# Cross-attention keys laid out one head to a row, exponentials summed by GpSimd, one divisor product per unit

### What does this kernel compute?

```python
# layer 0
scores = einsum('bhqd,bhkd->bhqk', hq, hk) / dk ** 0.5
mask = scores == 0.0
scores = where(mask, finfo(float32).min, scores)
attn_w = where(mask, 0.0, softmax(scores, axis=-1))
attn = einsum('bhqk,bhkd->bhqd', attn_w, hv)       # then heads joined, @ w_o
# layer 1
att = einsum('bhqd,bhkd->bhqk', qh, kh) / sqrt(DH)
att = softmax(where(mask[None, None], att, -inf), axis=-1)
out = einsum('bhqk,bhkd->bhqd', att, vh)           # then heads joined, @ wo.T
# whole
x = x + attn0(ln(x)); x = x + xattn0(ln(x)); x = x + int8_ffn(ln(x))
x = x + gla(ln(x));   x = x + xattn1(ln(x)); x = x + bitnet_ffn(ln(x))
```

### Which lines change?

The keys are padded from 154 to 156 and laid out in three tiles of 104 rows, 52 keys of one head and the same 52 of the other, so that a row belongs to the same head in all three tiles. GpSimd adds the three tiles of exponentials of a unit (four additions of 104 x 1024 elements), and one group of four products (`D`) of that sum by ones gives the divisor, in place of one group for each tile. `N` waits for `D`. The orders in `XA_BODY` are new, and the second layer has six tiles of exponentials in place of five. Sums are kept in memory of two weights of the gated stage, which are loaded in that stage.

```diff
-MT = (103, 103, 102)
+KEYS = 52
+ROWS = 2 * KEYS
+CTXP = 3 * KEYS
+PAIR = 3 * ROWS
...
+    v_mask, den = np.zeros((P, P)), np.zeros((P, 32))
+    par = np.arange(ROWS) // KEYS
+    v_mask[:ROWS] = par[:, None] == (np.arange(P) // DH % 2)[None, :]
+    den[:ROWS] = par[:, None] == (np.arange(32) // DH)[None, :]
+    sel = np.zeros((4, 32, ROWS))
+    for r in range(ROWS):
+        sel[:, r // KEYS, r] = -1
+        sel[:, 2 + r // KEYS, r] = -1
+    c["v_mask"] = v_mask
+    c["den_rows"] = den
...
-        "PE": "V0.1+1 M1.0+1 W0.0+0 W0.1+0 W0.2+0 M1.1+1 T1.2+0 P0.0+1 M1.2+1 M1.3+1 M1.4+1 W1.0+0 W1.1+0 W1.2+0 M1.5+1 Q0.0+2 T0.0+1 M1.6+1 "
-              "M1.7+1 O0.0+0 T0.1+1 M0.0+2 X0.0+3 P1.0+1 M0.1+2 M0.2+2 T0.2+1 V0.0+3 M0.3+2 M0.4+2 T1.0+1 M0.5+2 T1.1+1 M0.6+2 M0.7+2",
-        "ACT": "r0.0-1 N0.0+0 T1.2+0 P0.0+1 N1.0+0 Q0.0+2 T0.0+1 "
-               "T0.1+1 X0.0+3 P1.0+1 T0.2+1 T1.0+1 T1.1+1",
-        "DVE": "M1.1+2 N0.0+1 M1.2+2 M1.3+2 M1.4+2 M1.5+2 N1.0+1 x0.0+4 M1.6+2 M1.7+2 p1.0+2 O0.0+1 M0.0+3 "
-               "M0.1+3 M0.2+3 M0.3+3 M0.4+3 M0.5+3 V0.0+4 S0.0+1 M0.6+3 V0.1+3 M0.7+3 M1.0+3 p0.0+3",
+        "PE": "M0.0+1 X0.0+2 P1.0+0 M0.1+1 M0.2+1 T0.2+0 M0.3+1 M0.4+1 T1.0+0 M0.5+1 T1.1+0 M0.6+1 V0.0+2 M0.7+1 W0.0+0 W0.1+0 W0.2+0 M1.0+1 V0.1+1 D0.0+0 T1.2+0 "
+              "M1.1+1 Q0.0+2 P0.0+1 M1.2+1 M1.3+1 M1.4+1 W1.0+0 W1.1+0 W1.2+0 M1.5+1 D1.0+0 T0.0+1 M1.6+1 M1.7+1 O0.0+0 T0.1+1",
+        "ACT": "N1.0+1 T0.0+2 T0.1+2 X0.0+4 P1.0+2 T0.2+2 T1.0+2 T1.1+2 N0.0+2 T1.2+2 Q0.0+4 P0.0+3 r0.0+1",
+        "DVE": "M1.7-1 p1.0-1 O0.0-2 M0.0+0 M0.1+0 M0.2+0 M0.3+0 M0.4+0 M0.5+0 x0.0+2 S0.0-2 M0.6+0 M0.7+0 V0.1+0 M1.0+0 N0.0-1 p0.0+0 V0.0+2 M1.1+0 M1.2+0 M1.3+0 "
+               "M1.4+0 M1.5+0 N1.0-1 M1.6+0",
     },
     {
-        "PE": "P0.0-1 M1.5-1 M1.6-1 T0.0-1 M1.7-1 M0.0+0 M0.1+0 X0.0+1 M0.2+0 M0.3+0 O0.0-2 M0.4+0 V0.0+1 T0.1-1 T0.2-1 M0.5+0 M0.6+0 P1.0-1 "
-              "M0.7+0 T1.0-1 T1.1-1 T1.2-1 W0.0-1 W0.1-1 M1.0+0 M1.1+0 W0.2-1 W1.0-1 W1.1-1 V0.1+0 W1.2-1 M1.2+0 M1.3+0 Q0.0+1 M1.4+0",
-        "ACT": "T1.0+0 T1.1+0 T1.2+0 N0.0+0 r0.0-1 N1.0+0 Q0.0+2 "
-               "P0.0+1 T0.0+1 X0.0+3 T0.1+1 T0.2+1 P1.0+1",
-        "DVE": "x0.0+4 V0.1+2 p0.0+2 M1.2+2 N1.0+1 M1.3+2 M1.4+2 M1.5+2 M1.6+2 M1.7+2 M0.0+3 M0.1+3 M0.2+3 M0.3+3 p1.0+2 "
-               "O0.0+1 M0.4+3 S0.0+1 M0.5+3 M0.6+3 M0.7+3 T0.0+2 T0.2+2 V0.0+4 T1.0+2 T1.2+2 M1.0+3 N0.0+2 M1.1+3",
+        "PE": "P1.0-1 D1.0-2 T1.0-1 T1.1-1 M0.1+0 M0.2+0 X0.0+1 M0.3+0 M0.4+0 T1.2-1 M0.5+0 W0.0-1 W0.1-1 V0.0+1 W0.2-1 M0.6+0 M0.7+0 D0.0-1 O0.0-2 Q0.0+1 M1.0+0 "
+              "M1.1+0 P0.0+0 M1.2+0 M1.3+0 T0.0+0 M1.4+0 M1.5+0 M1.6+0 V0.1+1 M1.7+0 T0.1+0 T0.2+0 M0.0+1 W1.0-1 W1.1-1 W1.2-1",
+        "ACT": "P1.0+1 N1.0+0 T1.0+1 r0.0-1 T1.1+1 X0.0+3 T1.2+1 N0.0+1 Q0.0+3 P0.0+2 T0.0+2 T0.1+2 T0.2+2",
+        "DVE": "V0.0+3 M0.0+2 T0.2+1 S0.0-1 N1.0+0 T1.0+1 M0.1+2 M0.2+2 M0.3+2 M0.4+2 M0.5+2 T1.2+1 x0.0+4 M0.6+2 M0.7+2 N0.0+1 p0.0+2 O0.0+0 M1.0+2 M1.1+2 M1.2+2 "
+               "M1.3+2 M1.4+2 M1.5+2 V0.1+3 M1.6+2 M1.7+2 T0.0+2 p1.0+2",
...
-        w = [sb(f"w{j}", 4 * BLK) for j in range(5)]
+        w = [sb(f"w{j}", 4 * BLK) for j in range(5 if zero_mask else 6)]
+        ahead = len(w)
...
+        wsum = [R.t[n] for n in LATE] if zero_mask else [R.t["gWo"], mf[:, 0:2 * BLK]]
...
-                        junk[:, at * CTX:(at + 1) * CTX], ps[:, bank("M", m, u) + h // 2, off:off + CTX], mask,
+                        junk[:, at * CTXP:(at + 1) * CTXP].rearrange("p (j k) -> p j k", j=3), each(ps[:, bank("M", m, u) + h // 2, 0:PAIR])[:, :, h % 2, :], mask,
                         1.0, -3e38, ALU.add, ALU.max, mx[u % 2][:, m * 4 + h:m * 4 + h + 1])
...
+            for u in range(XA_UNITS):
+                tiles = [w[(u * 3 + n) % ahead][0:ROWS, :] for n in range(3)]
+                exponentials_ready(pool, u, 0)
+                exponentials_ready(pool, u, 1)
+                if u > 0:
+                    pool.wait_ge(d_done, u)
+                for h in range(2):
+                    ins = nc.gpsimd.tensor_tensor(wsum[h][0:ROWS, :], tiles[0][:, h * 2 * BLK:(h + 1) * 2 * BLK], tiles[1][:, h * 2 * BLK:(h + 1) * 2 * BLK], ALU.add)
+                ins.then_inc(wsum_own, 1)
+                pool.wait_ge(wsum_own, u + 1)
+                exponentials_ready(pool, u, 2)
+                for h in range(2):
+                    ins = nc.gpsimd.tensor_tensor(wsum[h][0:ROWS, :], wsum[h][0:ROWS, :], tiles[2][:, h * 2 * BLK:(h + 1) * 2 * BLK], ALU.add)
+                ins.then_inc(w_summed, 1)
...
-                    for part in range(2):
-                        for g in range(4):
-                            c = n * D + kk * P + 32 * g
-                            lhsT = vb[b][0:MT[n], c:c + 32] if part == 0 else W["den_rows"][0:MT[n], n * 32:(n + 1) * 32]
-                            ins = nc.tensor.matmul(ps[32 * g:32 * g + 32, bank(st, 0, u) + part, :], lhsT, w[(u * 3 + n) % 5][0:MT[n], g * BLK:(g + 1) * BLK],
-                                                   start=(n == 0), stop=(n == 2))
+                    for g in range(4):
+                        c = n * D + kk * P + 32 * g
+                        ins = nc.tensor.matmul(ps[32 * g:32 * g + 32, bank(st, 0, u), :], vb[b][0:ROWS, c:c + 32], w[(u * 3 + n) % ahead][0:ROWS, g * BLK:(g + 1) * BLK],
+                                               start=(n == 0), stop=(n == 2))
                     ins.then_inc(w_done, 1)
+                elif st == "D":
+                    pe.wait_ge(w_summed, u + 1)
+                    for g in range(4):
+                        ins = nc.tensor.matmul(ps[32 * g:32 * g + 32, bank("W", 0, u) + 1, :], W["den_rows"][0:ROWS, :], wsum[g // 2][0:ROWS, g % 2 * BLK:(g % 2 + 1) * BLK],
+                                               start=True, stop=True)
+                    ins.then_inc(d_done, 1)
...
-                        if u * 3 + n > 4:
-                            act.wait_ge(w_done, u * 3 + n - 4)
+                        if u * 3 + n >= ahead:
+                            act.wait_ge(w_done, u * 3 + n - ahead + 1)
+                            act.wait_ge(w_summed, (u * 3 + n - ahead) // 3 + 1)
...
-                    act.wait_ge(w_done, u * 3 + 3)
+                    act.wait_ge(d_done, u + 1)
...
+        @block.sync
+        def _(sp):
+            load_named(R, A, sp, LATE, R.s_g)
...
+            pool.wait_ge(R.s_g, 16 * len(LATE))
             nc.gpsimd.tensor_scalar(W["gWo"][:, :], W["gWo"][:, :], W["rms_w"][:, 0:1], None, ALU.mult).then_inc(wo_ready, 1)
...
-    c = np.concatenate([c, c], 2).reshape(B, KD, P, PAIR).transpose(2, 0, 1, 3)
+    c = np.concatenate([c, np.zeros((B, D, CTXP - CTX), c.dtype)], 2).reshape(B, D, 3, 1, KEYS)
+    c = np.concatenate([c, c], 3).reshape(B, KD, P, PAIR).transpose(2, 0, 1, 3)
```

More of the change, by code:

```diff
@@ L47 @@
 LENT = ("bw1", "bw2")
+LATE = ("gWv", "gWo")
 MIDDLE = ("x0_wq", "x0_wk", "x0_wv", "x0_wo")
@@ L818, in _ @@
             block_rstd(nc, R, act, logs_ready, 0, NB - 1)
-ROW0 = (0, MT[0], MT[0] + MT[1])
 XA_UNITS = NB * KD
@@ L844 @@
 XA_ROUND = (
-    (("N1.0.1", "y0"), ("S0.0.2", "z0"), ("S0.0.2", "y1"), ("S0.0.2", "z1"), ("S0.0.2", "y2"), ("S0.0.2", "z2")),
-    (("M1.0.3", "y0"), ("M1.6.3", "z0"), ("T1.0.3", "y1"), ("T1.0.3", "z1"), ("N0.0.3", "y2"), ("N1.0.3", "z2")),
+    (("O0.0.2", "y0"), ("O0.0.2", "z0"), ("S0.0.2", "y1"), ("S0.0.2", "z1"), ("S0.0.2", "y2"), ("N1.0.3", "z2")),
+    (("M0.4.3", "y0"), ("T1.0.3", "z0"), ("T1.2.3", "y1"), ("T1.2.3", "z1"), ("N1.0.3", "y2"), ("N1.0.3", "z2")),
 )
@@ L892, in xattn_stage @@
         kb = [[sb(f"kb{b}{kk}", PAIR) for kk in range(KD)] for b in range(B)]
+        each = lambda t: t.rearrange("p (j a k) -> p j a k", j=3, a=2)
         vb = [sb(f"vb{b}", 3 * D) for b in range(B)]
@@ L902, in xattn_stage @@
         else:
-            mb, mf, far = sb("mb", NT // B * PAIR, BF16), sb("mf", NT // B * CTX), sb("far", NT // B * CTX)
-            cap, cap_u = sb("cap", 2 * T, BF16), sb("cap_u", 2 * T, BF16)
+            mb, mf, far = sb("mb", NT // B * ROWS, BF16), sb("mf", NT // B * CTXP), sb("far", NT // B * CTXP)
+            cap, cap_u = [R.t[n][:, :].bitcast(BF16) for n in ("gWv", "gWg")]
+        wsum = [R.t[n] for n in LATE] if zero_mask else [R.t["gWo"], mf[:, 0:2 * BLK]]
         ps = ctx.enter_context(nc.psum_tensor(L + "ps", [P, 8, 512], F32))
@@ L918, in penalty, with penalty_rows @@
         def penalty(u, n, g):
+            return pen[u % 3][:, (n * 2 + g) * PAIR:(n * 2 + g + 1) * PAIR]
+        def penalty_rows(u, n, g, j):
             if zero_mask:
-                return pen[u % 3][:, (n * 2 + g) * PAIR:(n * 2 + g + 1) * PAIR]
+                return penalty(u, n, g)[:, j * ROWS:(j + 1) * ROWS]
             s = u // KD % (NB // B) * SUB + n // 2
-            return mb[:, s * PAIR:(s + 1) * PAIR]
+            return mb[:, s * ROWS:(s + 1) * ROWS]
         slot, reader = {}, []
@@ L928, in xattn_stage @@
```

(62 more changed lines are left out.)

11 lines of the change are left out of this document (5 added, 6 removed).

### What did one profiled run look like?

The page is one execution under the profiler, slowest core; times in us unless marked ns, Lnnn a source line. Parts: engine busy times, 40 slices in busy tenths (PEclk is TensorE's granted clock), DMA queues, the critical chain, the costliest instruction groups (busy, mean ns, idle before and its releaser), DMA issues. The chain is left out here.

```text
span 937.0 us, 18866 instructions
## 1 busy us (share of the span) xinstructions
PE 842.5 (90%) x6849; PEld 527.8 (56%) x6858; DVE 655.6 (70%) x2295; ACT 396.8 (42%) x780; POOL 51.3 (5%) x56
## 2 busy tenths in 40 slices
PE   3999997997799999972999999997999998899996
PEld 2666776884355444541547778785435344355665
DVE  6776775347886888839535546567887797878885
ACT  1444353222143434523674343442154443446777
POOL 2231221000000000000000000004000000000000
PEclk8899999999899999986899999999899998999999
DMA  9600002000000000000000000000000000000002
GB/s 334 214 2 2 2 3 91 1 0 1 1 2 1 2 1 2 1 1 0 1 1 2 1 2 1 1 2 1 1 2 1 1 2 1 1 1 1 1 24 68
DMA packets 11947, 18.21 MB, mean 19 GB/s; under 512 B 2640, under 2 KB 8400, under 8 KB 11472
## 3 DMA queue, kind: packets, MB, share of 16 engines
q1 hardware_dynamic: 11856, 17.00, 5.1%
HBM read 14.90 MB, written 2.10 MB: 18 GB/s over the span
## 5 line engine op out<-in xcount | busy, mean ns | idle before, releaser
L1186 ACT ACTIVATE xa_w<-xa_ps 103x1024 f32<-103x1024 f32 (+1 forms) x96 | 92.5, 1021 | 84.8 <-PE xa_ps L1132 65.1
L1101 PE MATMUL xa_ps<-xa_kb,xa_qt 32*128 32x308 f32 x512 | 78.6, 481 | 10.0 <-DVE xa_mx L968 5.2
L968 DVE CUSTOM_DVE_ANT_0 xa_junk<-xa_ps,xa_far 128x154 bf16<-128x154 f32 x256 | 63.5, 312 | 17.2 <-PE xa_ps L1101 17.1
L955 DVE TENSOR_SCALAR xa_pen<-xa_ps 128x616 bf16<-128x616 f32 x64 | 50.8, 794 | 25.5 <-PE xa_ps L1101 25.4
L968 DVE CUSTOM_DVE_ANT_0 xa_junk<-xa_ps,xa_pen 128x154 bf16<-128x154 f32 x256 | 66.0, 313 | 2.2
L1116 PE MATMUL xa_ps<-xa_qt,xa_kb 32*103 32x512 f32 (+1 forms) x384 | 57.7, 630 | 4.3 <-ACT xa_w L1186 2.7
L1101 PEld LDWEIGHTS xa_ps<-xa_kb,xa_qt 32*128 32x128 f32 x512 | 33.6, 188 | 46.6 <-issue 39.8
L1911 PE MATMUL bn_ps<-bn_hs,diag 128*128 128x512 f32 x112 | 53.2, 598 | 1.7 <-issue 1.7
L1146 PE MATMUL xa_ps<-xa_w,xa_vb 103*32 103x512 f32 (+1 forms) x384 | 50.6, 596 | 0.4
L1146 PE MATMUL xa_ps<-xa_w,w_den_rows 103*32 103x512 f32 (+1 forms) x384 | 50.2, 592 | 0.0
L968 DVE DVE_READ_ACCUMULATOR2_ANT xa_mx<- 128x1 f32 x512 | 42.0, 82 | 0.0
(11 more groups left out here) (285 smaller groups left out, 1741.7 us busy)
## 6 DMA issues: line engine op xcount, KB each, us to landing
x_res<-in_x SPq DMA_DIRECT2D x4, 512.0 KB, 5.4
w_bw<-in_bw SPq DMA_DIRECT2D x2, 1024.0 KB, 5.9
out_x<-x_res SPq DMA_DIRECT2D x4, 512.0 KB, 2.9
w_w<-in_w SPq DMA_DIRECT2D x2, 512.0 KB, 6.2
w_decay<-in_decay SPq DMA_DIRECT2D x1, 1024.0 KB, 8.0
w_ctx<-in_ctx SPq DMA_DIRECT2D x1, 616.0 KB, 9.2
w_x_wq<-in_x_wq SPq DMA_DIRECT2D x2, 256.0 KB, 7.7
w_x_wk<-in_x_wk SPq DMA_DIRECT2D x2, 256.0 KB, 7.7
```

The lines of the kernel that those rows point to most:

```text
L955: nc.vector.tensor_scalar(pen[u % 3][:, m * 2 * PAIR:(m + 1) * 2 * PAIR].rearrange("p (g k) -> p g k", g=2), ps[:, at:at + 2, 0:PAIR], 0.0 ...
L968: ins = nc.vector.tensor_tensor_reduce(junk[:, at * CTX:(at + 1) * CTX], ps[:, bank("M", m, u) + h // 2, off:off + CTX], mask, 1.0, -3e38, ...
L1101: ins = nc.tensor.matmul(ps[:, bank(st, n, u) + g, 0:PAIR], qt[i % 2][r, kk * BLK + s * P:kk * BLK + (s + 1) * P], kb[b][kk][r, :], start= ...
L1186: nc.scalar.activation(w[(u * 3 + n) % 5][0:MT[n], h * 2 * BLK:(h + 1) * 2 * BLK].rearrange("p (g n) -> p g n", g=2), ps[0:MT[n], at:at + ...
```

### How fast was the old version?

| | |
|---|---|
| time, median of 3 runs | 936.38 us (936.02 to 936.77) |
| profiled execution: its time, its span | 938.9 us, 937.0 us |
| TensorE matmul busy | 842.5 us, 90% |
| TensorE weight load busy | 527.8 us, 56% |
| VectorE busy | 655.6 us, 70% |
| ScalarE busy | 396.8 us, 42% |
| GpSimd busy | 51.3 us, 5% |
| mean granted clock of TensorE | 0.96 |

### What did the forecast say?

The prediction took TensorE to bound the kernel in the cross-attentions, with VectorE close behind. It summed 936.4 - 32 (less TensorE work) + 6 (VectorE waits) + 6 (stage ends) to 914.4 us, and predicted 914, 902 to 928 in 8 of 10 cases.

### Did it help?

Run time went up by 3.2%.

| | before | after |
|---|---|---|
| time, median of 4 runs | 936.20 us | 965.83 us (965.20 to 974.13) |
| ratio | | 1.0324 (95%: 1.0278 to 1.037) |
| profiled execution: span | 937.0 us | 964.2 us |
| first cross-attention, from its first to its last instruction | 203.4 us | 207.6 us |
| second cross-attention | 180.5 us | 205.2 us |

The change made the kernel 3.2% slower, where 914 us was forecast. The two cross-attentions lost 29 us; the other stages together gained about 2.

A forecast was written before the change was run, and what follows sets the result against it.

The forecast's parts named there:

- TensorE sets the pace, and less work for it reaches the end: Both cross-attentions: TensorE, busy 134.03 of 140 and 105.25 of 110 us, is the bound; net 32 us less work for it.
- The 256 products: Divisor products of the cross-attentions, cut from 384 to 128: 256 x 0.131 = 33.5 us leaves TensorE's path.
- The wider keys: Cross-attention score products go from 308 to 312 columns: about 1 us more of TensorE, and the rest about as much.
- VectorE keeps its work and is close behind; 6 us for that: Both cross-attentions: with TensorE's time shrunk, VectorE is busy for 89% and its waits show, 6 us lost in both together.
- The sums take 9.5 us of some 22 and so fit in: Steady part of the cross-attentions: four GpSimd additions, 9.5 us a unit, fit in the about 22 us a unit lasts.
- At the end of each stage 3 us for the last sum: End of each cross-attention: nothing covers the last two additions, 4.7 us; estimated loss 3 us a stage, 6 in all.
- The other way out: the divisor comes late and PSUM stays held, 40 us: Each of 16 units: divisor 2 to 3 us late, score products stall, 40 us, about 944 us; chance of slower 0.09.
- The late weight loads cost nothing, and the new orders have no term: Two weight loads land during the gated stage, long before first use, at no cost; the work orders got no estimate.
- the second 6 us: Ends of both cross-attentions: 3 us each for the uncovered last additions, the last term of the forecast's sum.

### Why was the prediction wrong?

The kernel was forecast at 914 us and took 965.8. The main cause is that GpSimd's additions hold VectorE's instructions on SBUF: VectorE's busy time rose from 655.6 to 713.6 us with the same 2295 instructions. The experiments of this table carry this. "By tile" means that TensorE makes the divisor products for each of the three tiles, as before; "once a unit" means the change, one group of products from GpSimd's sum. With additions of 8 columns the other columns are left out, so the divisor is not the true one.

| divisor | GpSimd | VectorE busy, us | ratio to before |
|---|---|---|---|
| by tile | nothing | 656.0 | 1.0001 |
| by tile | full additions, nobody waits | 694.2 | 1.0286 |
| once a unit | additions of 8 columns | 656.7 | 0.9764 |
| once a unit | 8 columns, ready at once, then full additions that no other engine waits for | 715.7 | 1.0387 |
| once a unit (the change) | full additions | 713.6 | 1.0324 |

With the divisor once a unit, holding VectorE takes the kernel from 0.9764 to 1.0387: 59 us more of VectorE's time and 6.2% of 936, that is 58 us, of the whole. With the divisor by tile the loss was 38 us of VectorE's time and 27 us of the whole. In the kernel whose sum is ready at once and whose full additions follow, TensorE waited for sums for only 1.3 us in all: they were not late.

Point by point:

- *TensorE sets the pace, and less work for it reaches the end.* Right, as long as GpSimd is quiet: the kernel with additions of 8 columns took 916.04 us, 22 us less than the kernel before by its ratio of 0.9764. The 256 products were taken at 33.5 us and were worth 26.8 of TensorE's busy time (845.1 with them, 818.3 without), 0.105 us each and not 0.131. The wider keys were taken at some 2 us and cost 2.6 (845.1 after 842.5).
- *VectorE keeps its work and is close behind; 6 us for that.* This is the step that failed. VectorE keeps its work but not its durations, and for the holds the sum had no term at all. From 690 to 800 us the minimum with the mask went from 1215 to 1622 ns on average, and a 32-column instruction from 182 to 1428 ns, while what reads PSUM stayed as it was (the masked maxima 314 ns after 312). Over the whole execution these two groups and the normalisations make up 49.6 of the 58 us. VectorE was busy for 96.12 of 110 us there, and TensorE only for 97.49 where it had been busy for 105.25. VectorE was already at 83% before, and with TensorE relieved there was no slack for 58 us more.
- *The sums take 9.5 us of some 22 and so fit in.* The duration was nearly right (2.37 to 2.74 us an addition by group, forecast 2.37), and in 12 of the 16 units the sum was there before TensorE came to its products. What it means for the other engine was left out: an engine idle in the profile was taken as free.
- *At the end of each stage 3 us for the last sum.* Too small. TensorE waited for sums for 5.8 us in the first cross-attention and 7.2 in the second, in the last two units of each. At the end of the first, before the last sum's products, it waited 4.88 us, four normalisations of VectorE took 8.20 us instead of 1.6 (0.41 us each before), and ScalarE stood idle for 13.3 us behind them.
- *The other way out: the divisor comes late and PSUM stays held, 40 us.* It exists and is smaller. With sums made late by GpSimd and VectorE not held (some 8 us a unit, 657.1 us busy), the ratio was 0.991 against 0.9764 with prompt sums, about 14 us. This alone would have left the kernel faster than before. The changed kernel's sums take 10.0 us of GpSimd a unit, and what the rest adds was not measured.
- *The late weight loads cost nothing, and the new orders have no term.* Right: with the divisor products by tile and no sums on GpSimd, everything else of the change in place, the ratio was 1.0001 (0.9976 to 1.0026).
- *The sum.* Its terms, 936.4 - 32 + 6 + 6, make 916.4 us and not 914.4. That the kernel with additions of 8 columns comes so near to either is partly luck: in it no sum is late, so the second 6 us have no part in it, and 22 us were gained where the other terms give 26.

How VectorE's lost time reached the whole shows in TensorE's time over the two cross-attentions together:

| kernel | length, us | TensorE busy | TensorE idle | granted clock, first and second |
|---|---|---|---|---|
| before | 383.9 | 349.2 | 34.7 | 0.96, 0.96 |
| changed, additions of 8 columns | 360.3 | 327.8 | 32.5 | 0.94, 0.98 |
| changed | 412.8 | 348.7 | 64.1 | 0.91, 0.87 |
| changed, each addition in four of 256 columns | 405.1 | 348.6 | 56.6 | 0.90, 0.89 |

Next to the kernel with additions of 8 columns, the changed kernel has the same products, and TensorE is idle for 32 us more and busy for 21 us more. Most of the added idle time is waits for VectorE: the gaps before products that ended with its work add up to 44 us, after 23 with additions of 8 columns; those that ended with a sum add up to 13.0 us, after 0. The longer busy time goes with a lower clock. Where TensorE had waited, the granted clock fell: at the end of the first cross-attention TensorE was busy for 1.92 of 6.8 us, waiting for the last sum, and then ran for 13.4 us at 0.50, the lower of its two levels (1.2 GHz). In the middle of the second, from 703.5 to 782.6 us, the kernel before kept it busy for 75.5 of 79.1 us at 1.00. How much of the 21 us is the clock's alone was not separated.

The Trainium skill, SBUF — State Buffer, section "Who interferes with whom", states the rule behind the holds: GpSimd has only VectorE's second pair of SBUF ports; an instruction of VectorE with two SBUF inputs meets a GpSimd instruction that reads SBUF, and tensor_scalar in its two-port modes meets any; whoever starts first keeps the pair for the whole instruction. The trace agrees to 0.05 us: the 32-column instruction that began 0.12 us into an addition ended 0.05 us after it.

Holding times shrink with the length of GpSimd's instructions. With each addition in four of 256 columns, the longest hold of the 32-column instruction was 0.53 us instead of 2.17 and VectorE was busy for 682.8 us. The kernel still took 1.0277 of the time before, where the whole additions gave 1.0324: 31 us less of VectorE's time gave some 4 us, with overlapping intervals. The trace shows where it went. TensorE's waits for VectorE did fall, from 44 to 27 us. But the additions of a unit had become longer, 12.5 us of GpSimd in place of 10.0, and TensorE now waited for sums for 22.6 us in place of 13.0, in 6 units in place of 4. Its busy time stayed at 349 us, at a clock that was as low. So part of what the shorter holds gave was taken back by later sums; why the clock stayed low was not separated.

### What carries over to other kernels?

Before work goes to an idle GpSimd, list the VectorE instructions that would run beside it: a tensor_scalar on SBUF alone, or an instruction with two SBUF inputs, can be held for a whole GpSimd instruction; those with an operand in PSUM were not. VectorE's time lost is a first price of the move, and a rough one: 38 us of it cost 27 here and 59 cost 58, but with the additions cut in four 26 us of it went with some 48. Test the move cheaply by letting GpSimd do the same additions on memory that nobody reads. And when an engine's busy time rises at an unchanged count of instructions, compare durations by form before looking at the order of work.

### What did the runs show of the hardware?

- A 32-column VectorE tensor_scalar, 0.18 us alone, took 2.26 to 2.35 us in the 7 of 16 cases in which it began during a GpSimd addition of 2.4 us; the minimum over 1024 columns, 1.22 us alone, up to 3.38 us.
- The hold goes both ways: one addition of GpSimd took 3.34 us (at 728.23 us of the changed kernel) while VectorE's minimum ran, against 2.37.
- Memsets of one column, each reported as 98 ns, follow each other every 34 to 36 ns when nothing separates them. Such a row of 62, 2.1 us long, held a tensor_scalar for up to 2.07 us, and did not touch a tensor_tensor with two SBUF inputs (1218 to 1227 ns). Rows of 11 such memsets, each waiting for the one before, hardly held anything: the 32-column instruction took 182 ns in the median and 244 at most.
- VectorE's tensor_reduce (1.22 us), reciprocal (0.18 us) and batch statistics (0.41 us) kept their lengths when they began during an addition, of 1024 or of 256 columns.
